# Row sums from ones beside the values in the context matmul, and contexts scaled once per block

## What was changed

The values are stored with 32 columns of ones beside each head's 32 values, in two buffers (`v_ones`), and `add_context` uses two column tiles of 64, each over all 512 queries, so that rows 32 to 63 of each tile's result are row sums. The query-major exponentials (`row_sums`) and the TensorE transpose of maxima and reciprocals (`turn_negmax`) are gone; the masked scores go to a buffer that nobody reads (`dropped`). The shift is taken with one reduction for a step, split, and turned by a VectorE transpose. ScalarE copies the odd tile's result (`odd_half`). Unscaled contexts and sums are stored to memory; the sums of three blocks together, and of the last block, are loaded, inverted, stored and loaded broadcast, and each block's contexts are multiplied once (GpSimd for blocks 0 to 2, VectorE for the last). The last block's output projection moves from the first to the second block of hidden layers.

```diff
                 def add_context(n, h, g):
                     if g == 0:
-                        pe.wait_ge(inv_turned, n + 1)
+                        pe.wait_ge(context_summed, max(n, 1))
...
                     pe.wait_ge(weights_ready, 8 * n + 2 * g + 3)
                     for j in (2 * g, 2 * g + 1):
                         for i in range(2):
-                            for t in range(2):
-                                at = (2 * i + t) * HD
-                                mm = pe.matmul(ps[at:at + HD, 6 + h % 2, 0:TB // 2],
-                                               v_all[:, 2 * j + i, h * HD:(h + 1) * HD],
-                                               weights[:, j % 4, i, t * (TB // 2):(t + 1) * (TB // 2)],
-                                               start=(j == 0), stop=(j == 7), tile_position=(0, at))
+                            at = 2 * i * HD
+                            mm = pe.matmul(ps[at:at + 2 * HD, 6 + n % 2, :],
+                                           v_ones[j // 4][:, (2 * j + i) % (NT // 2), h, :],
+                                           weights[:, j % 4, i, :], start=(j == 0), stop=(j == 7),
+                                           tile_position=(0, at))
                     mm.then_inc(context_added, 1)
...
-                        if j == 3 and n + 1 < N:
-                            turn_negmax(n + 1, (n + 1) % H)
...
-                def row_sums(n, b, h, a):
-                    act.wait_ge(negmax_ready, TPB * n + a + 1)
-                    act.activation(masked[:, a % 2, :], masked[:, a % 2, :], ACT.Exp,
-                                   bias=negmax[:, h % 2, a:a + 1],
-                                   accum_out=rowsum[:, h % 4, a:a + 1]).then_inc(rowsum_ready, 1)
+                def odd_half(n):
+                    act.wait_ge(context_added, 4 * n + 6)
+                    act.wait_ge(context_summed, n + 1)
+                    act.activation(part[:, :], ps[2 * HD:4 * HD, 6 + n % 2, :], ACT.Copy).then_inc(part_ready, 1)
...
+                def shift_step(m, k):
+                    if k == 0:
...
+                        dve.tensor_reduce(negmax, piecemax[:, m % 2, :, :], AX.X, ALU.max,
+                                          negate=True).then_inc(negmax_ready, 1)
+                    elif k == 1:
...
+                        dve.tensor_copy(shifts[:, 0:TPB], negmax).then_inc(shift_high, 1)
+                    elif k == 2:
...
+                        dve.tensor_tensor(shifts[:, TPB:2 * TPB], negmax, shifts[:, 0:TPB].bitcast(F32),
+                                          ALU.subtract).then_inc(shift_split, 1)
+                    elif k == 3:
...
+                        dve.transpose(turned_shifts[:, m % 2, :], shifts[:, :].bitcast(F32)).then_inc(shift_turned, 1)
...
                     for u in range(UNITS):
                         a, k = u // UPT, u % UPT
-                        if k == 0:
-                            at_least(dve, rowsum_ready, TPB * n + a - 1)
                         wait_apart(dve, maxima_scores, UNITS * n + u + 1)
-                        dve.tensor_tensor_reduce(masked[:, a % 2, k * 512:(k + 1) * 512], ps[:, u % 2, :],
+                        dve.tensor_tensor_reduce(dropped[:, u % 2, :], ps[:, u % 2, :],
...
-                def scale_context(n, h):
-                    pool.wait_ge(context_summed, n + 2)
-                    pool.wait_ge(inv_in, 32 * (n + 1))
-                    pool.tensor_tensor(total[:, h % 2, :], total[:, h % 2, :], rT[:, :], ALU.mult)\
+                def scale_context(b):
+                    pool.wait_ge(cT_in[b % 2], 16 * (b // 2 + 1))
+                    pool.wait_ge(inv_in, 16 * H * (b + 1))
+                    pool.tensor_tensor(cT[:, b % 2, :, :], cT[:, b % 2, :, :], rT[0][:, :, :], ALU.mult)\
                         .then_inc(context_scaled, 1)
```

More of the change, by code:

```diff
@@ L66, in graph_attention_and_experts @@
         ctx_cols = dram("ctx_cols", [D, T], F32)
-        inv_rows = dram("inv_rows", [NB * H + 1, TB], F32)
+        sum_cols = dram("sum_cols", [NB * H, TB], F32)
+        inv_rows = dram("inv_rows", [NB * H, TB], F32)
         TOPK = 2
@@ L129, in graph_attention_and_experts @@
         adjA = at("adjA", [P, 2, T], I32, M_ADJA)
-        v_all = at("v_all", [P, NT, D], F32, M_V)
+        v_ones = [at(f"v_ones{i}", [P, NT // 2, H, 2 * HD], F32, where) for i, where in enumerate((M_MASKED, M_V))]
         ks = at("ks", [KR + 2, H, T], F32R, M_KS)
@@ L210, in graph_attention_and_experts @@
         negmax_ready = sem("negmax_ready")
-        rowsum_ready = sem("rowsum_ready")
-        sums_out = [sem(f"sums_out{i}") for i in range(2)]
-        negmax_turned = sem("negmax_turned")
         shift_high = sem("shift_high")
         shift_split = sem("shift_split")
+        shift_turned = sem("shift_turned")
         shift_rows = [sem(f"shift_rows{i}") for i in range(4)]
@@ L223, in graph_attention_and_experts @@
         context_out = [sem(f"context_out{i}") for i in range(2)]
+        sums_in = sem("sums_in")
         inv_ready = sem("inv_ready")
-        inv_turned = sem("inv_turned")
+        inv_out = sem("inv_out")
         inv_in = sem("inv_in")
         context_scaled = sem("context_scaled")
+        v_ones_set = sem("v_ones_set")
         wch_in = sem("wch_in")
@@ L247, in graph_attention_and_experts @@
         extra = at("extra", [P, WH], F32, M_MASKB + 5 * KB)
[L248 to L258, removed]
+        part = at("part", [2 * HD, TB], F32, M_PART)
+        total = at("total", [2 * HD, TB], F32, M_PART + 2 * KB)
+        SMALL = M_PART + 4 * KB
+        piecemax = at("piecemax", [P, 2, TPB, UPT], F32, SMALL)
+        shifts = at("shifts", [P, HD], F32R, SMALL + 128)
+        turned_shifts = at("turned_shifts", [P, 2, HD], F32, SMALL + 256)
+        credit = at("credit", [P, 6], F32, SMALL + 512)
+        dropped = at("dropped", [P, 2, TB], BF16, M_TURN)
+        negmax = shifts[:, 2 * TPB:3 * TPB].bitcast(F32)
+        LB = NB - 1
+        rT = [at(f"rT{i}", [P, DC, TB], F32, where) for i, where in enumerate((M_MASKB + 9 * KB, M_WALL))]
+        sums_t = [at(f"sums_t{i}", [P, w * H, TPB], F32, where)
+                  for i, (w, where) in enumerate(((LB, M_MASKB + 13 * KB), (1, SMALL)))]
+        inv_t = [at(f"inv_t{i}", [P, w * H, TPB], F32, where)
+                 for i, (w, where) in enumerate(((LB, M_MASKB + 14 * KB), (1, SMALL + 128)))]
         adjT_t = adjT.rearrange("(i p) t -> p i t", p=P)
@@ L480, in store_shift @@
                 def store_shift(n, h):
-                    sp.wait_ge(shift_split, n + 1)
-                    for r, rows in enumerate((shift_hi, shift_lo)):
-                        sp.dma_start(qs[KR + r:KR + r + 1, h % 4, :].bitcast(F32), rows[:, h % 2, :].bitcast(F32))\
+                    sp.wait_ge(shift_turned, n + 1)
+                    to = qs[KR:KR + 2, h % 4, :].bitcast(F32).rearrange("k (a q r) -> k a q r", a=TPB, r=HD)
+                    for q in range(P // HD):
+                        sp.dma_start(to[:, :, q, :], turned_shifts[q * HD:q * HD + 2 * TPB, h % 2, :])\
@@ L485, in store_shift @@
                             .then_inc(shift_rows[h % 4], 16)
                 def store_context(n, b, h):
[L489 to L507, removed]
+                    sp.wait_ge(context_summed, n + 2)
@@ new lines, in store_context, with contexts_stored, block_rows @@
+                    sp.dma_start(ctx_out[h, :, bass.ds(b * TB, TB)], total[0:HD, :]).then_inc(context_out[h % 2], 16)
+                    sp.dma_start(sum_cols[n:n + 1, :], total[HD:HD + 1, :]).then_inc(context_out[h % 2], 16)
+                def contexts_stored(b):
+                    for i in range(2):
+                        sp.wait_ge(context_out[i], 16 + 32 * (H // 2) * (b + 1))
+                def block_rows(i):
+                    return slice(0, LB * H) if i == 0 else slice(LB * H, NB * H)
@@ new lines, in load_sums, with store_inv @@
+                def load_sums(i):
+                    contexts_stored((LB - 1, LB)[i])
+                    sp.dma_start(sums_t[i][:, :, :], sum_cols[block_rows(i), :].rearrange("h (p a) -> p h a", a=TPB))\
+                        .then_inc(sums_in, 16)
+                def store_inv(i):
+                    sp.wait_ge(inv_ready, i + 1)
+                    sp.dma_start(inv_rows[block_rows(i), :].rearrange("h (p a) -> p h a", a=TPB),
+                                 inv_t[i][:, :, :]).then_inc(inv_out, 16)
+                    sp.wait_ge(inv_out, 16 * (i + 1))
@@ L509, in load_constants, with load_inv @@
+                def load_inv(b):
+                    for i in range(H):
+                        c, at_ = i // HPC, i % HPC * HD
+                        sp.dma_start(rT[b // LB][at_:at_ + HD, c, :],
+                                     inv_rows[b * H + i:b * H + i + 1, :].rearrange("o t -> (o t)")
+                                     .partition_broadcast(HD)).then_inc(inv_in, 16)
                 def load_constants():
@@ L516, in load_context @@
```

(146 more changed lines are left out.)

54 lines of the change are left out of this document (11 added, 43 removed).

## The program it belongs to

```python
q = (ht @ Wq + bq).reshape(T, H, HD) / jnp.sqrt(jnp.float32(HD))   # T = 2048, H = 8, HD = 32
k = (hs @ Wk + bk).reshape(S, H, HD)
v = (hs @ Wv + bv).reshape(S, H, HD)
logits = jnp.einsum('thd,shd->hts', q, k)
logits = jnp.where(edge_mask[None] != 0, logits, NEG)
probs = jax.nn.softmax(logits, axis=-1)
ctx = jnp.einsum('hts,shd->thd', probs, v).reshape(T, D)
attn = ctx @ Wo + bo
...
```

## The kernel as it stood

| | before |
|---|---|
| time, median of 3 runs | 1026.6 us |
| the profiled execution: span | 1022.0 us |
| TensorE (PE) busy | 940.2 us (92%) |
| VectorE (DVE) busy | 675.5 us (66%) |
| ScalarE (ACT) busy | 726.5 us (71%) |
| GpSimd (POOL) busy | 550.1 us (54%) |
| 300 to 400 us: PE, DVE, ACT, POOL busy | 98.2, 81.8, 93.5, 67.3 us |
| granted TensorE clock in 110 to 632 us | 1.00 |

### Its profile

How to read it: one execution, slowest core, us unless ns; L and a number is a source line. 1 busy time by engine, 2 the same in 40 slices (tenths; PEclk the granted TensorE clock), 3 DMA queues, 4 the chain that set the end, 5 groups by cost and what they waited for, 6 DMA issues and landing times. The chain is left out here.

```text
span 1022.0 us, 20745 instructions
## 1 busy us (share of the span) xinstructions
PE 940.2 (92%) x6686; PEld 571.0 (56%) x6750; DVE 675.5 (66%) x2002; ACT 726.5 (71%) x913; POOL 550.1 (54%) x485
## 2 busy tenths in 40 slices
PE   2797999999999999999999999989958999999993
PEld 1364444444444444444444455457646898898872
DVE  7787777887878887879787865646653644343331
ACT  4554999899999899998999985735513645545551
POOL 6647387767575767666666887201464423223311
PEclk9898999999999999999999999989986999999997
DMA  9597766754547544376466445771544322322323
GB/s 294 165 265 207 206 212 217 268 173 134 169 150 276 172 172 164 128 262 206 141 228 214 160 169 212 273 326 42 189 144 165 66 44 49 60 44 45 49 34 98
DMA packets 74298, 168.43 MB, mean 165 GB/s; under 512 B 13586, under 2 KB 42386, under 8 KB 68242
## 3 DMA queue, kind: packets, MB, share of 16 engines
q1 hardware_dynamic: 50354, 97.99, 29.5%
q0 software_dynamic: 19984, 67.93, 22.0%
q10 hardware_dynamic: 3856, 1.19, 0.5%
HBM read 120.84 MB, written 61.96 MB: 179 GB/s over the span
## 5 line engine op out<-in xcount | busy, mean ns | idle before, releaser
L1071 DVE CUSTOM_DVE_ANT_0 masked<-ps,maskA 128x512 f32<-128x512 f32 x512 | 346.2, 688 | 96.4 <-PE ps L1788 94.1
L1587 ACT ACTIVATE masked<-masked,negmax 128x2048 f32<-128x2048 f32 x128 | 256.6, 2005 | 33.5 <-DVE negmax L1077 30.6
L1788 PE MATMUL ps<-ks,qs 96*128 96x512 f32 x512 | 256.0, 534 | 13.1 <-DVE piecemax L1071 12.9
L1690 ACT ACTIVATE weights<-ps 128x1024 f32<-128x1024 f32 x256 | 248.5, 1009 | 19.7 <-PE ps L1813 19.2
L1811 PE MATMUL ps<-qs,ks 98*128 98x512 f32 x512 | 225.8, 500 | 0.6 <-DMA qs<-shift_lo 0.5
L1813 PE MATMUL ps<-maskB,identb 128*128 128x512 bf16 x448 | 176.0, 393 | 0.0
L1788 PEld LDWEIGHTS ps<-ks,qs 96*128 96x128 f32 x512 | 98.9, 193 | 96.2 <-DVE piecemax L1071 81.3
L957 POOL DMA_INDIRECT sum_rows<-y,ids x39 | 60.2, 1543 | 153.7 <-DVE y L1302 129.4
L1825 PE MATMUL ps<-weights,v_all 128*32 128x256 f32 x2048 | 137.1, 385 | 0.0
L797 POOL TENSOR_SCALAR maskB<-adjB 128x1024 bf16<-128x1024 int32 x32 | 116.5, 3642 | 37.4 <-DMA adjB<-in_adjT 34.0
L1813 PEld LDWEIGHTS ps<-maskB,identb 128*128 128x128 bf16 x512 | 50.0, 98 | 127.8 <-issue 125.3
(11 more groups left out here) (231 smaller groups left out, 1158.6 us busy)
## 6 DMA issues: line engine op xcount, KB each, us to landing
expert_rows<-pad_rows POOLq DMA_DIRECT2D x73, 272.0 KB, 5.9
split_weights<-whl POOLq DMA_DIRECT2D x36, 512.0 KB, 3.4
adjA<-in_adj SPq DMA_DIRECT2D x16, 1024.0 KB, 7.5
adjB<-in_adjT SPq DMA_DIRECT2D x32, 512.0 KB, 5.6
wall<-split_weights SPq DMA_DIRECT2D x16, 1024.0 KB, 16.3
wch<-in_w1T POOLq DMA_DIRECT2D x14, 512.0 KB, 5.6
wch<-in_w2T POOLq DMA_DIRECT2D x14, 512.0 KB, 5.9
xr<-expert_rows SPq DMA_DIRECT2D x16, 272.0 KB, 2.8
```

Of the source, the lines that this page charges most:

```text
L1071: dve.tensor_tensor_reduce(masked[:, a % 2, k * 512:(k + 1) * 512], ps[:, u % 2, :], maskA[:, a, k * 512:(k + 1) * 512], 1.0, NO_EDGE, ALU ...
L1587: act.activation(masked[:, a % 2, :], masked[:, a % 2, :], ACT.Exp, bias=negmax[:, h % 2, a:a + 1], accum_out=rowsum[:, h % 4, a:a + 1]).t ...
L1690: act.activation(weights[:, j % 4, :, :], ps[:, 2 + 2 * (j % 2):4 + 2 * (j % 2), :], ACT.Exp).then_inc(weights_ready, 1)
L1788: pe.matmul(ps[:, u % 2, :], qs[0:KR, h % 4, a * P:(a + 1) * P], ks[0:KR, h, k * 512:(k + 1) * 512], start=True, stop=True)\
```

## Measured

Change in run time: +10.1%.

The kernel takes 1128.8 us after the change (median of 4 runs, 1127.6 to 1129.5); the kernel before, 1026.4 us beside it. The ratio is 1.101, 95% interval 1.099 to 1.104: 102 us slower. The profiled execution has a span of 1127.8 us.

The account below looks back on a forecast made before the run. TensorE was taken to set the pace in the steady attention. 1026.6 + 109 (wider contexts) - 15 (transpose, VectorE slack) - 4 (prologue) = 1117 us, taken as 1112 for further relief; range 1070 to 1136 us.

Parts of the forecast that it names:

- the longer stream of the context matmuls: Context groups on TensorE: 8 records of twice the columns, only two tiles side by side, 1.7 us against 0.83.
- the prediction's step: Growth of each context group by 0.85 us: 3.4 us a head of four groups, 109 us over 32 heads.
- The 0.21 us per record: Price of one float32 matmul record, from two 256-column value matmuls over the whole array: four records in 0.83 us.
- That ScalarE didn't set the pace: Steady attention: TensorE sets the pace; ScalarE and VectorE are close behind, but their waits cost TensorE little.
- the strongest way to a faster kernel: Rival: ScalarE paces the weights loop; without its 8 us, heads of 16.5 us give about 1020 us; chance of faster 0.05.
- 4 us gain in the prologue: ScalarE's lost 2 us query-major exponentials pay only in the prologue, perhaps 4 us.
- the scaling by block: End of attention: block-wise scaling takes several DMA round trips, but first hidden layers run over it; counted as nothing.
- the transpose gone from TensorE: Transpose of the shifts leaves TensorE, 0.1 us a head; part of about 15 us counted with VectorE's slack.
- slack of VectorE between the pieces: Score pieces: VectorE's slack could return up to 0.2 us a group, 26 us; about 15 us counted with the transpose.
- relief that may reach further: Whole kernel: allowance for relief reaching beyond the counted terms, lowering the sum from 1117 to 1112 us.
- the stretch where it was looked for: Four pieces with their key scores: 2.58 us start to start, against 2.35 for eleven 512-column streams.
- The lower end of the range: Whole kernel: 1070 us, the fastest time in the predicted range of 1070 to 1136 us.

## Looking back

### Why the prediction was right in time, and in which steps not

**The main cause is the longer stream of the context matmuls on TensorE, and it was foreseen.** With values and ones together in tiles of 64, only two lie side by side, so each group of context matmuls streams twice the columns through each tile. The trace has 1.00 us for a group before and 1.87 us after, with four groups a head and 32 heads: 111 us; the prediction's step was 0.85 us and 109 us. Streaming 512 columns in the four tiles of the old kernel, with nothing else changed, cost 94 us (1023.7 to 1117.6 us) of the 102 us that the change cost. Putting ones and values into four 32-wide tiles instead of two 64-wide ones left the new kernel where it was (1127.9 against 1128.8 us), so the price is columns per tile and not the tile's width. The Trainium skill ("TensorEngine Tiling (Array Packing)", Available Configurations) lists two tiles of 128x64 and four of 128x32; these runs agree with that sharing: 1.00 us for 8 matmuls of 256 columns in four tiles, 1.87 us for 4 of 512 in two.

The 0.21 us per record, on which the 109 us rest, came from one row of the old trace, four records in 0.83 us. The next three such rows show 0.67 to 0.68 us, which would have given 0.17 us and 87 us in all. The projection's 16 records in 3.62 us, each 0.38 us long and overlapping, are 0.216 us apart, so the row chosen was the sound one.

**That ScalarE didn't set the pace was right.** It was 93% busy in the steady part, and the strongest way to a faster kernel was that it did pace the loop (about 1020 us). Cutting its 2 us exponentials to 0.3 us in the old kernel changed nothing: 1023.0 against 1023.7 us, ratio 0.9997. The prediction's 4 us gain in the prologue from that relief didn't show in this run either, nor in the new kernel's trace, where the first exponential of weights starts at 105.2 us, against 103.0 in the old one's.

**The step that failed is the end.** The prediction said that the scaling by block, several transfers long, would lie under the first hidden layers and counted nothing. In the trace TensorE waited 5.9 us for GpSimd's product of the third block and 5.5 us for VectorE's of the fourth, and then ran both projections slower after its granted clock had fallen, 4.6 us more. With projections that don't wait for the scaling the kernel took 1111.7 us in place of 1128.8: 17 us. The third block's projection runs inside the last head, where no hidden layer can cover it, and its wait isn't one for transfers: contexts and reciprocals had landed by 706 us, and the multiplication began at 724, because GpSimd's program has it only after the layer-norm factors of the second block and the splitting of weights. That moving it ahead of them would remove the wait was not tried. Only the fourth block's wait is the chain of transfers that the prediction meant, 18.5 us long, of which the hidden layers covered 13.

**The terms on the other side had about the right sum, but not for the reasons given.** The prediction took off 15 us for the transpose gone from TensorE and for slack of VectorE between the pieces, 4 for the prologue, and 5 more for relief that may reach further: 24 in all. The groups' 111 us became 94 us when the longer stream alone was put into the old kernel, so 17 us came back without any relief of the change. About half of it lies in the steady heads (19.6 against 16.4 us, 3.2 us, where four groups ask for 3.4 to 3.5); the rest in heads where VectorE had held TensorE before, above all those in which it makes the next block's masks (18.3 to 18.5 us, then 20.1 to 20.3). That second part is slack of VectorE, as the prediction said, but not in the stretch where it was looked for: four pieces took 2.58 us start to start in both traces, while the pieces' waits for VectorE fell from 3.6 to 0.3 us in 200, so VectorE was not what kept the stretch above 2.35 us. What does was not tried.

What the rest of the change gives back is about 6 to 9 us: 94 for the streams plus 17 for the scaling make 111 us, and 102 were measured; and the new kernel without the waits took 1111.7 us where the old one with 512 columns took 1117.6. The traces place about 2 us in the steady heads (19.53 us against 19.60) and 4 us behind the last exponential of weights (377.8 us from its start to the end against 381.9). Which part of the change gives them, the transpose gone from TensorE included, was not tried by itself.

So the 85 us forecast above the old time met 102 us. The forecast was 109 less 24; the runs show 111 less 17 less 9, plus 17 for the scaling. That the reliefs came to 26 us where 24 were counted is in part luck, as the prologue gave nothing and the slack lay elsewhere; the scaling at the end is the whole of what was missing. The lower end of the range, 1070 us, has no sum behind it.

**The new kernel has a cost that its long streams hide.** With 9/16 of the context columns it took 1049.6 us where 1033 were expected, and without the waits for the scaling as well, 1029.8 us: the columns brought back 79 and 82 us of 96. Steady heads became 3.0 us shorter, as the streams say, but the heads with much work on VectorE and GpSimd didn't. In the worst, VectorE's tiny copy of shifts lasted 3.9 us beside a busy GpSimd (0.17 us at the median), TensorE waited 2.7 us, its granted clock fell to 0.50, and the head took 22.5 us instead of 16.5.

### What to carry to other kernels

Price a matmul that carries extra output columns (ones for row sums) by the columns that each tile streams on the engine that sets the pace: if the output grows from 32 to 64 wide, only half as many tiles run side by side, and the sums aren't free, whatever they take off ScalarE. Work taken from an engine that is 93% busy is worth nothing while its waits don't reach the one that is 98% busy. When a scaling moves from each head to each block, follow the last blocks' chain to the matmul that needs it: the transfers, and also the place of the multiplication in its engine's program. Then add the slower clock that a wait of some 5 us left behind here. And when an ablation takes work away from a kernel with a known wait, check whether the starting time has that wait in already.

### What the runs showed of the hardware

- A context group of 512 columns took the same 1.86 to 1.87 us in four 32-wide column tiles (16 records) and in two 64-wide ones (8 records): twice as many float32 matmuls cost nothing.
- After waits of 4.7 to 7.6 us the same 16-record projection took 5.6 to 6.5 us in place of 3.6; in the new kernel the mean granted clock was 0.66 over the third and 0.57 over the fourth. After a wait of 2.7 us, in the kernel with 9/16 of the columns, it was 0.50 over the next 4.6 us.
- VectorE's copy of 128 x 4 values took 166 ns at the median of 32, and 3.89 and 3.74 us in one head each of the two kernels with 9/16 of the columns, while GpSimd ran several 128 x 1024 instructions one behind the other. That GpSimd holds it up is argued from the times, not tried.
- VectorE's masked maximum took 688 ns before and 687 ns after, although its output shrank from float32 to bfloat16 and went to a small buffer that nobody reads: with the piece as its input in PSUM, the output's size didn't matter.
